# Masks of the attention's values, written by GpSimd instead of ScalarE

### What does this kernel compute?

```python
xn = _layernorm(x, norm1_w, norm1_b)
qkv = (xn @ qkv_w.T + qkv_b).reshape(Bx, Nx, 3, H, hd).transpose(2, 0, 3, 1, 4)
q, k, v = (qkv[0], qkv[1], qkv[2])
attn = jax.nn.softmax(jnp.einsum('bhqd,bhkd->bhqk', q, k) * scale, axis=-1)
o = jnp.einsum('bhqk,bhkd->bqhd', attn, v).reshape(Bx, Nx, C)
x = x + (o @ proj_w.T + proj_b)
xn2 = _layernorm(x, norm2_w, norm2_b).reshape(-1, C)
...
return x + moe_out.reshape(Bx, Nx, C)
```

### Which lines change?

The step `vm` moves from ScalarE's walk of the list to GpSimd's, at the same places of the list. The wait for the loads, the three blocks and the semaphore are the same; the activation with a scale per partition becomes a `tensor_scalar` multiplication by the same column, in place. In GpSimd's walk the step `vm` stands between the `stats` steps.

```diff
@@ -680,6 +680,13 @@
             nstat = 0
             for step in STEPS:
                 kind, g = step[0], step[-1]
+                if kind == "vm":
+
+                    half = step[1]
+                    pool.wait_ge(v_loaded[2 * g + half], 16 * HS)
+                    for h in range(HS):
+                        v = VS[:, 4 * half:4 * half + 4, :].rearrange("p i (s x) -> p i s x", s=NS)[:, :, :, HW * h:HW * (h + 1)]
+                        pool.tensor_scalar(v, v, const_("slab", HS * NT)[:, HD * h:HD * h + 1], None, ALU.mult).then_inc(v_masked[2 * g + half], 1)
                 if kind == "stats":
 
                     n = 2 if step[1] in "ab" else 1
@@ -907,13 +914,6 @@
                     for i, t in enumerate(tiles_of("b", g)):
                         ps = full(act, ("vt", t))
                         freed(A(VT[:, i, :, 0:HD], ps[0:T, 0:C].rearrange("p (h d) -> p h d", h=NH), ACT.Copy), ("vt", t))
-                if kind == "vm":
-
-                    half = step[1]
-                    act.wait_ge(v_loaded[2 * g + half], 16 * HS)
-                    for h in range(HS):
-                        v = VS[:, 4 * half:4 * half + 4, :].rearrange("p i (s x) -> p i s x", s=NS)[:, :, :, HW * h:HW * (h + 1)]
-                        A(v, v, ACT.Copy, scale=const_("slab", HS * NT)[:, HD * h:HD * h + 1]).then_inc(v_masked[2 * g + half], 1)
                 if kind == "exp":
```

### Where does the old version spend its time?

How to read it: one execution, slowest core, us unless ns; L and a number is a source line. 1 busy time by engine, 2 the same in 40 slices (tenths; PEclk the granted TensorE clock), 3 DMA queues, 4 the chain that set the end, 5 groups by cost and what they waited for, 6 DMA issues and landing times.

```text
span 338.8 us, 7332 instructions
## 1 busy us (share of the span) xinstructions
PE 304.0 (90%) x2495; PEld 257.4 (76%) x2495; DVE 198.4 (59%) x529; ACT 187.2 (55%) x491; POOL 82.6 (24%) x88
## 2 busy tenths in 40 slices
PE   8997996689698999999988999999999999999940
PEld 5985784467467696859766788798999999999930
DVE  0734998797997663145666888876244444444240
ACT  1044444924669647668778997224655555555420
POOL 9710002000000102010100001113345666666332
PEclk9999999959979999999999999999999999999995
DMA  7990000000000069169713343223123333333222
GB/s 218 359 319 10 0 3 0 1 0 2 0 0 0 0 216 333 38 175 291 231 45 82 86 116 126 80 61 103 46 41 56 57 56 57 51 53 52 28 28 23
DMA packets 24112, 29.18 MB, mean 86 GB/s; under 512 B 6138, under 2 KB 19818, under 8 KB 24074
## 3 DMA queue, kind: packets, MB, share of 16 engines
q1 hardware_dynamic: 20186, 23.87, 23.5%
q0 software_dynamic: 3888, 4.81, 9.1%
HBM read 23.56 MB, written 5.11 MB: 85 GB/s over the span
## 4 chain that ended last, share of the span: by engine, by line
PE 52%; DVE 14%; DMA 10%; ACT 9%; issue 7%; SPq 3%; POOL 2%; POOLq 1%; DVEq 0%; ACTq 0%
PE banks L1666 7%; DMA out<-ffn 6%; PE banks L1637 6%; PE banks L1505 5%; PE banks L1389 5%; PE banks L1395 4%; PE banks L1390 4%; PE banks L1646 3%; PE banks L1398 2%; ACT patch L901 2%; PE banks L1472 2%; DMA patch<-in_xp 2%; PE banks L1473 2%; PE banks L1549 1%; PE banks L1561 1%
## 5 line engine op out<-in xcount | busy, mean ns | idle before, releaser
L689 POOL TENSOR_TENSOR rs<-va,consts 128x4 f32<-128x4 f32 (+3 forms) x16 | 14.6, 914 | 187.3 <-DVE va L1040 99.3
L972 ACT ACTIVATE ffn<-banks,ffn 128x128 f32<-128x128 f32 x120 | 33.1, 376 | 29.8 <-PE banks L1646 24.4
L721 POOL DMA_INDIRECT out<-ffn x20 | 32.4, 1622 | 37.0 <-DMA out<-ffn 27.5
L1666 PE MATMUL banks<-arena,ffn 128*128 x240 | 41.1, 327 | 0.0
L1666 PEld LDWEIGHTS banks<-arena,ffn 128*128 128x128 f32 x240 | 38.7, 190 | 0.3 <-issue 0.2
L711 POOL DMA_INDIRECT vs<-xh_scratch,ffn x21 | 21.2, 1010 | 18.6 <-issue 8.2
L791 ACT ACTIVATE ht<-banks,chans 128x256 f32<-128x256 f32 (+3 forms) x32 | 16.9, 584 | 10.1 <-PE banks L1445 9.8
L1505 PE MATMUL banks<-rvw,ffn 128*128 128x192 f32 x108 | 19.2, 328 | 1.1 <-ACT ffn L872 1.1
L1338 DVE TENSOR_SCALAR kvrw<-patch,ffn 128x192 f32 x20 | 6.6, 329 | 22.8 <-issue 13.3
L1430 PEld LDWEIGHTS banks<-arena,patch 128*128 128x128 f32 x108 | 17.8, 190 | 1.9 <-issue 1.0
L1430 PE MATMUL banks<-arena,patch 128*128 128x192 f32 x108 | 19.0, 329 | 0.2
(11 more groups left out here) (233 smaller groups left out, 701.3 us busy)
## 6 DMA issues: line engine op xcount, KB each, us to landing
arena<-in_w SPq DMA_DIRECT2D x8, 576.0 KB, 7.6
patch<-in_xp SPq DMA_DIRECT2D x8, 384.0 KB, 6.2
arena<-in_w1a SPq DMA_DIRECT2D x8, 384.0 KB, 7.0
vs<-v_scratch SPq DMA_DIRECT2D x24, 114.8 KB
arena<-in_w1b SPq DMA_DIRECT2D x16, 96.0 KB, 5.8
out<-h SPq DMA_DIRECT2D x1, 864.0 KB
ffn<-in_kfw SPq DMA_DIRECT2D x1, 768.0 KB, 7.8
patch<-in_b SPq DMA_DIRECT2D x1, 768.0 KB, 4.5
```

Of the source, the lines that this page charges most:

```text
L721: pool.indirect_dma_start(out[:, :], bass.IndirectOffsetOnAxis(ap=IS[:, j:j + 1], axis=0), YG[j % 2], None, compute_op=ALU.add).then_inc(s ...
L972: ins = A(HST[j % 2][:, 128 * m:128 * (m + 1)], ps[:, 128 * (m % 3):128 * (m % 3 + 1)], ACT.Gelu, bias=BIAS[j % 4][:, m:m + 1])
L1666: ins = mm(ps[:, 0:C], HST[j % 2][:, 128 * k:128 * (k + 1)], W2[:, bass.ds(e, 1), C * k:C * (k + 1)], start=(k == 0), stop=(k == HB - 1))
```

### How long did it take before?

| | |
|---|---|
| median of 3 runs | 340.55 us (338.63, 340.55, 340.59) |
| span of the profiled execution | 338.8 us |
| TensorE (PE) busy | 304.0 us, 90% of the span |
| VectorE (DVE) busy | 198.4 us, 59% |
| ScalarE (ACT) busy | 187.2 us, 55% |
| GpSimd (POOL) busy | 82.6 us, 24% |
| chain of waits that ended last | PE 52%, DVE 14%, DMA 10%, ACT 9%, issue 7% |

### Faster or slower?

The edit cost 1.2% of the run time.

The change makes the kernel slower. Its median is 344.69 us over 8 executions against 340.49 us over 8 of the kernel before; the ratio is 1.0123, with a 95% interval from 1.0080 to 1.0166. The profiled execution of the change took 341.86 us (its span is 339.7 us) and is one of the two shortest; the other six took 344.53 to 345.79 us. These two groups differ in TensorE's mean granted clock, a share of its full speed: 0.977 in the two, 0.956 to 0.962 in the six. So the trace shown first lacks a part of the loss, which two later profiles show. The ratios leave out one execution, of 347.83 us in the run with the last two groups on GpSimd, which lay over 1.5% above the fastest of its kernel.

What follows compares the result with a forecast made beforehand. TensorE was taken to bound the kernel from 165 to 205 us. Gains of 2.6 and 1.4 us made 4.0 us, capped by 3.2 us of idle TensorE and taken as 2 us: 338.4 us, between 335.8 and 340.9.

Steps and rivals of the forecast that it cites:

- the 0.43 us that was forecast: A mask of 272 columns on GpSimd, by a straight line through two rows: some 0.43 us, 1.3 us a group.
- That the kernel is bound by TensorE there and that a freer ScalarE gives back about 2 us: From 165 to 205 us TensorE is busy 36.8 of 40 us; of its 3.2 us idle, 2 us come back.
- That only the last group would come to stand behind a power: On GpSimd only the last group waits behind the power at 204.71 us, starting about 0.6 us later than on ScalarE.
- The last group's room, "a microsecond or more": Between the last group of masks and its matmuls: a microsecond or more to spare for its later start.
- That the powers would not be held up by the loads: In GpSimd's queue the layer norms' powers wait behind the masks, but the loads come well before the powers.
- The strongest way to the slower side: GpSimd masks of 1 us or more slow VectorE; experts start 2 to 3 us later: 343 us; slower, chance 0.08.

### Why was the prediction wrong?

The main cause: on GpSimd a mask takes 0.98 us, in the one-operation form that the change uses, and not the 0.43 us that was forecast. Three masks then take 2.9 us where ScalarE took 1.38 us, and three of the last groups are ready too late: TensorE waits 1.30, 0.82 and 1.31 us for them. The first of these is late by the price alone; the second and third also stand behind a layer norm's power in GpSimd's queue. With nothing altered but the form of the mask (multiply, then add zero; 0.48 us each) the kernel took 340.10 us instead of 344.7, a ratio of 0.9998 to the kernel before.

- **That the kernel is bound by TensorE there and that a freer ScalarE gives back about 2 us** held for the early half. With the masks of only the first two groups on GpSimd, where they have room, and the others left on ScalarE, the kernel took 338.20 us, a ratio of 0.9941. The idle time of TensorE from 165 to 185 us fell from 1.95 to 0.90 us.
- **That only the last group would come to stand behind a power was wrong too.** The second half of the third group, `vm:1:2` in the list, stands behind `stats:g:0`. In the kernel before, ScalarE began it ahead of that power (rows of three timelines: ScalarE, GpSimd, TensorE):

```profile
194.52 1.42 ACT L916 ACTIVATE vs<-vs,consts 108x272 f32<-108x272 f32 x3
...
195.41 0.70 POOL L689 TENSOR_TENSOR rs<-va,consts 128x2 f32<-128x2 f32 x1 [29.93 <-DVE va L1040]
...
206.94 0.68 PE L1561 MATMUL banks<-vs,pt 108*64 108x51 f32 x16
```

  With masks of 0.48 us TensorE still waited 0.6 us for this group, and the kernel came level with the one before. So at nearly the forecast's price, too, the 2 us would not have come.
- **The last group's room, "a microsecond or more", was 0.7 us.** In the kernel before, ScalarE's masks of that group ended at 206.20 us and TensorE's products of it started at 206.94 us (the third row above). In the change the group started at 204.68 us behind its power, as forecast, but ended at 207.78 us, and TensorE had been idle for 1.31 us by then. With masks of 0.48 us TensorE did not wait for it, so at that price there was room enough.
- **Price and order.** With two groups moved ahead of the powers in GpSimd's queue and the price unchanged, the kernel took 340.62 us, a ratio of 1.0013, and of the three waits only the first, of 1.30 us, was left. So the cheaper form alone and the other order alone each take away the net loss, and neither comes near the 338.20 us of the early half alone. That the powers would not be held up by the loads was right; it was the masks that were held up by the powers.
- **The clock was left out.** From the power ahead of the first masks to the experts' first gather the change loses 1.8 us at its full clock. In two profiles of the change with some multiplications added on GpSimd well ahead of the late masks, TensorE's clock fell to half, 1.2 GHz, just behind the last wait, and the loss there was 4.5 and 4.6 us, so the fall is worth some 2.7 us. Six of the change's eight executions had the lower mean clock and took 344.53 to 345.79 us, the other two 341.86 and 341.98 us. Before the fall TensorE had worked 2.48 of 4 us, waiting for the last masks; the same idle time went without a fall in the profile of the change itself. With matmuls that do no work put ahead of the waits, none of fourteen executions had a mean clock under 0.966. The Trainium skill, in "TensorE: Matmul & The Clock Gate", section "What's actually happening", says that activity is what releases the throttle; the trace agrees where 0.50 was granted behind the wait and 1.00 where it was filled, but the 1.00 behind the same wait in the profile of the change shows that the wait does not decide it alone. That keeping the clock also brings the kernel's time down was not shown: with the smaller number of those matmuls the experts' part of the profile was 2.4 us longer, for a reason that stays open, and the median stayed at 344.67 us.
- **The strongest way to the slower side was in the main the one that happened**: masks of 1 us, late last groups, 343 us. It was given a chance of 0.08, and no row of the same form stood behind its price or behind the likelier one. The part of it that lets VectorE slow down beside the masks is in the trace with 0.3 us at a time, twice. It holds nothing of the clock.

### What carries over to other kernels?

Take an instruction's price from a row of the same engine and the same form, the number of operations included; a row of another form can be off by two even where the tile's size is scaled well. Where work moves to an emptier engine, look at each place where its result is wanted at once and what stands ahead of it in the new queue: the early masks gained 2 us with the dear form, and the late ones lost more. Waits of about a microsecond on a TensorE that is nearly full may cost more than themselves (here the lower clock came in six of eight executions), so look at the granted clock behind them, in more than one execution.

### What did the runs show of the hardware?

- A multiplication with one operation on GpSimd took 0.89 to 1.09 us for 108x272, and the same with a second operation, which does more, 0.42 us with constants, 0.48 us with a column and a constant, and 0.56 us with two columns.
- The same forms beside a VectorE at work (17.2 of the 20 us from 60 to 80 us) took 0.63 to 2.29 us. The other way round, VectorE's normalisation of two tiles took 0.67 us before and 0.99 us where it ran beside a group of masks:

```profile
204.80 0.99 DVE L1063 TENSOR_SCALAR xh<-x,mv,rs 128x192 f32<-128x192 f32 x2
```

  The Trainium skill, in "SBUF — State Buffer", section "SBUF: two separate sides", says that VectorE and GpSimd share a pair of ports, and that of a GpSimd instruction and a VectorE instruction that needs the pair the one that starts first holds it to its end. The trace is in keeping with that by a lengthening of 0.32 us, less than one mask's 0.98 us; that the ports are its reason no run here shows.
- The part behind the first gather took 106.5 to 107.2 us in nine profiles, and 108.8 and 109.2 us in the two kernels with added matmuls 20 us and more ahead of it. The difference lies in one or two of the 20 scatters, 5.4 to 6.1 us from one start to the next where some 4.5 us is usual. Nothing in these runs says why, and one profile without added matmuls has such a scatter too, of 5.45 us.
